# Sources of a deformable convolution from a pixel-major DRAM scratch, and the steps between two stages spread over three engines

**Trace summary.** How to read it: one execution, slowest core, us unless ns; L and a number is a source line. 1 busy time by engine, 2 the same in 40 slices (tenths; PEclk the granted TensorE clock), 3 DMA queues, 4 the chain that set the end, 5 groups by cost and what they waited for, 6 DMA issues and landing times.

```text
span 560.9 us, 7920 instructions; the slowest of 8 cores (558.1 to 560.9 us)
## 1 busy us (share of the span) xinstructions
PE 488.7 (87%) x2512; PEld 313.0 (56%) x2512; DVE 362.8 (65%) x815; ACT 347.0 (62%) x805; POOL 191.5 (34%) x404
## 2 busy tenths in 40 slices
PE   0598999999576997899999999999998999999980
PEld 0343334555375344567666674555676767877660
DVE  3402377999877789977656986534566666666414
ACT  1265523343131015999888986756898999999623
POOL 1000004686763177656333633212221443222000
PEclk9999999999976997999999999999999999999995
DMA  8566634050000000000000000000000002000003
GB/s 238 151 148 160 153 80 114 23 117 29 5 1 2 2 13 12 1 3 0 1 0 2 0 2 3 2 14 6 6 1 1 1 1 116 2 0 2 0 1 119
DMA packets 10406, 21.46 MB, mean 38 GB/s; under 512 B 3189, under 2 KB 5257, under 8 KB 10232
## 3 DMA queue, kind: packets, MB, share of 16 engines
q1 hardware_dynamic: 10360, 20.89, 14.3%
HBM read 5.27 MB, written 3.21 MB: 15 GB/s over the span
## 4 chain that ended last, share of the span: by engine, by line
PE 53%; ACT 15%; DVE 13%; issue 8%; SPq 5%; DMA 2%; POOL 2%; ACTq 0%; POOLq 0%; DVEq 0%
PE pair L1592 10%; PE pair L1603 9%; PE pair L1631 6%; PE pair L1576 6%; ACT pair L998 6%; SPq L754 5%; PE pair L1559 4%; PE pair L1523 4%; PE pair L1560 3%; ACT S L1002 3%; ACT sampled L976 3%; PE pair L1614 3%; DVE x L1275 2%; DVE S L1335 2%; DMA x<-in_x 2%
## 5 line engine op out<-in xcount | busy, mean ns | idle before, releaser
L998 ACT ACTIVATE pair<-pair 121x560 f32<-121x560 f32 (+1 forms) x180 | 125.1, 695 | 31.3 <-PE pair L1631 30.6
L1335 DVE SCALAR_TENSOR_TENSOR S<-pair,S 121x280 f32<-121x280 f32 (+1 forms) x180 | 86.5, 481 | 72.4 <-ACT S L1002 70.8
L1592 PE MATMUL pair<-S,gT 121*128 121x225 f32 (+3 forms) x416 | 131.5, 400 | 1.4 <-DVE S L1345 0.5
L1603 PE MATMUL pair<-sampled,def_w 128*128 128x280 f32 (+2 forms) x378 | 123.3, 414 | 0.9 <-ACT sampled L976 0.9
L976 ACT ACTIVATE sampled<-pair 128x225 f32<-128x225 f32 (+2 forms) x208 | 84.8, 409 | 14.6 <-PE pair L1592 13.5
L1226 DVE SCALAR_TENSOR_TENSOR xp<-pair,gw,vp 128x448 f32<-128x448 f32 x119 | 77.7, 676 | 12.0 <-PE pair L1560 10.8
L1002 ACT ACTIVATE S<-pair 121x280 f32<-121x280 f32 (+1 forms) x180 | 79.8, 443 | 0.1
L1603 PEld LDWEIGHTS pair<-sampled,def_w 128*128 128x128 f32 x378 | 69.3, 189 | 15.5 <-ACT sampled L976 2.1
L1592 PEld LDWEIGHTS pair<-S,gT 121*128 121x128 f32 x416 | 67.7, 190 | 16.1 <-ACT sampled L976 6.1
L832 POOL TENSOR_TENSOR y_im<-y_im,xp 128x448 f32<-128x448 f32 x42 | 45.3, 1079 | 47.3 <-DVE xp L1232 41.6
L832 POOL TENSOR_TENSOR xp<-xp 128x448 f32<-128x448 f32 x42 | 46.0, 1096 | 31.3 <-DVE xp L1232 27.3
(11 more groups left out here) (155 smaller groups left out, 672.0 us busy)
## 6 DMA issues: line engine op xcount, KB each, us to landing
stage<-xp SPq DMA_DIRECT2D x48, 130.2 KB, 2.4
stage<-xp SPq DMA_DIRECT2D x72, 72.2 KB, 2.1
x<-in_x SPq DMA_DIRECT2D x2, 896.0 KB, 6.7
out<-d_im SPq DMA_DIRECT2D x1, 1568.0 KB, 5.4
x<-in_x SPq DMA_DIRECT2D x2, 672.0 KB, 8.3
out<-vp SPq DMA_DIRECT2D x3, 448.0 KB, 3.7
def_w<-in_def_w SPq DMA_DIRECT2D x1, 576.0 KB
sel<-in_sel SPq DMA_DIRECT2D x1, 429.6 KB
```

Source lines behind the costliest of these rows:

```text
L998: nc.scalar.activation(both, both, ACT.Abs).then_inc(ax_ready.sem, 1)
L1335: nc.vector.scalar_tensor_tensor(to, bank[2 * (q % 2) + 1][0:SRC, 0:columns(q // TAPS)], -1.0, to, ALU.add, ALU.mult).then_inc(p_ready.sem, 1)
L1592: mm(bank[BANKS["sample", i, k][0][0]][:, 0:nt * SIZE[b] * SIZE[j]], gT[:, j, :], s_of(i)[:, t0:t0 + nt, :, START[j]:START[j] + SIZE[j]], ...
L1603: last = mm(bank[BANKS["conv", i, p][0][0]][:, 0:n], def_w[:, t, :], samples_of(i)[:, t, at:at + n], start=t == 0, stop=t == TAPS - 1)
```

**Old kernel.**

| stretch of core 4, us | what runs | PE busy | DVE busy | ACT busy | POOL busy | granted PE clock |
|---|---|---|---|---|---|---|
| 100 to 140 | taps of image 0, first half of image 1 | 39.65 | 36.96 | 16.58 | 27.64 | 1.00 |
| 140 to 180 | end of the taps, attention, x1, norm | 25.73 | 33.03 | 8.72 | 24.34 | 0.74 |
| 180 to 195 | offset convolution, tap weights of image 1 | 14.21 | 10.52 | 0.00 | 1.40 | 1.00 |
| 240 to 280 | bands beside taps of image 1 | 38.92 | 27.94 | 38.09 | 21.20 | 1.00 |
| 280 to 320 | bands, attention and x1 of image 1 | 37.36 | 29.28 | 34.63 | 16.21 | 1.00 |
| 360 to 400 | bands, offset convolution of image 1 | 39.14 | 20.29 | 27.64 | 9.92 | 1.00 |
| 440 to 480 | bands | 39.54 | 25.65 | 37.95 | 16.01 | 1.00 |
| 480 to 520 | bands | 39.19 | 26.36 | 37.89 | 8.86 | 1.00 |

**Reference program.**

```python
# x: (16, 128, 56, 56) float32
def _L0_conv_ref(x, ...):                       # x here is the group-normed input
    k = relu(bn(conv(x, ke_w, groups=8, 3x3)))
    w = conv1x1(relu(bn(conv1x1([x, k] interleaved, em1_w, groups=2))), em2_w, groups=2) + em2_bias
    w = gn(w, gn_g, gn_b, 16)                   # 16 groups of 9 taps, at each pixel
    v = bn(conv1x1(x, c1_w, groups=2))
    y = (patches3x3(v) * repeat(w, 8)).sum(over 9 taps)
    y = relu(bn(y))
    gap = (y + k).mean((2, 3))
    a = softmax(relu(bn(gap @ se1)) @ se2, over 2)
    return y * a[0] + k * a[1]

def _L1_conv_ref(x, ...):                       # x here is group-normed too
    offset = conv3x3(x, offset_w) + offset_b    # 18 channels: (dy, dx) for each tap
    samp = bilinear samples of x at (tap position + offset), zero outside
    out = einsum('bkhwc,ock->bohw', samp, weight)
    return relu(gn(out, 32 groups) * gamma + beta)

x = x + _L0_conv_ref(_gn(x), ...)
x = x + _L1_conv_ref(_gn(x), ...)
```

**Change tried.** Sources: once for each image, 28 transposes in 7 groups turn the normed x1 into pixel-major form; ScalarE (image 0) or VectorE (image 1) copies each group out of PSUM, and a DMA stores it to a scratch in DRAM. Each band then loads its 10 windows straight into one of two `gT` buffers by 11 DMAs. Window copies, the transposes of each band and their PSUM copies are gone, and so samples may use more PSUM banks. Between the tap-weight stage and the offset convolution: ScalarE makes two thirds of `diag`, the high parts of the weights and the second part of the offsets; the first tap waits for the first third of the weights; image 0's x1 is made by TensorE for chunks 1, 3, 5 (`ident`, and `ident` scaled by a0, a1) and by VectorE alone for the others; the last chunk of the taps has four pair sums on VectorE instead of two; `keep_clock` (idle matmuls) shrinks from 30 and 18 to 0 and 5.

```diff
-WIN_GROUPS = -(-TILES // WIN_TILES)
+PIX_GROUPS = SLOW_GROUPS
+PIX_SRC = SLOW_ROWS * PADW
...
-PAIR_FIRST, PAIR_SECOND = (1, 3), (2, 4)
-PAIR_ADDED = (3, 5)
-ADDS = TAPS - 1 - len(PAIR_FIRST)
+PAIRS, LAST_PAIRS = ((1, 2, 3), (3, 4, 5)), ((1, 2, 3), (3, 4, 5), (5, 6, 7), (7, 8, 8))
+ADDS = TAPS - 1 - len(PAIRS)
...
+BY_PE = (1, 3, 5)
...
-    out += [("w_moments", 0), *k[0:4], ("w_mean", 0), ("w_var", 0), ("w_scale", 0), ("diag", 0, 0), *c1(1, 0), *k[4:6]]
-    out += [("rows", 0, 0), ("diag", 0, 1), ("weights", 0, 0), *k[6:8], ("rows", 0, 1), ("diag", 0, 2), ("weights", 0, 1)]
-    out += [*c1(1, 1), ("rows", 0, 2), ("weights", 0, 2), *em1(1, 0), ("h_low", 1, 0)]
-    rest = []
+    out += [("w_moments", 0), *k[0:4], ("w_mean", 0), ("w_var", 0), ("w_scale", 0), *[("diag", 0, p) for p in range(3)]]
+    out += [("c1", 1, 0), *k[4:6], *[("rows", 0, p) for p in range(3)], ("weights", 0, 0), ("weights", 0, 1), ("w_low", 0, 0)]
+    out += [("weights", 0, 2), ("w_low", 0, 1), ("w_low", 0, 2), ("v", 1, 0), *k[6:8]]
+    rest = [*em1(1, 0), ("h_low", 1, 0), *c1(1, 1)]
...
-    out += [("logits", 0), ("exp", 0), ("att", 0), ("keep_clock", 30)]
-    out += [("x1_sum", 0, i) for i in range(CHUNKS + 2)]
-    out += [("x1_moments", 0), ("x1_mean", 0), ("keep_clock", 18), ("x1_scale", 0)]
+    out += [("logits", 0), ("exp", 0), ("att", 0), ("x1_diag", 0)]
+    out += [("x1_mm", 0, c) for c in BY_PE]
+    for c in range(0, CHUNKS, 2):
+        out += [("x1_dve", 0, c)]
+        out += [("x1_dve", 0, c - 1)] if c else []
+    out += [("x1_moments", 0), ("x1_mean", 0), ("keep_clock", 5), ("x1_scale", 0)]
...
         if u < BESIDE_OFF:
-            out += [("rows", 1, u), ("weights", 1, u)]
-        else:
-            beside_off = steps - BESIDE_OFF
-            out += early[(u - BESIDE_OFF) * len(early) // beside_off:(u + 1 - BESIDE_OFF) * len(early) // beside_off]
+            out += [("rows", 1, u), ("weights", 1, u), ("w_low", 1, u)]
+        elif u % 2:
+            beside_off = (steps - BESIDE_OFF + 1) // 2
+            v = (u - BESIDE_OFF) // 2
+            out += early[v * len(early) // beside_off:(v + 1) * len(early) // beside_off]
+        if BESIDE_OFF <= u < BESIDE_OFF + PIX_GROUPS:
+            out += [("pixels", 0, u - BESIDE_OFF)]
...
+    for k in range(PIX_GROUPS):
+        at(done + 3 + (k + 7) // TAPS, (k + 7) % TAPS, ("pixels", 1, k))
...
-        free = CHUNKS - EARLY <= step < CHUNKS - EARLY + 3 or step > CHUNKS - EARLY + 6
-        banks = (4, 5, 7) if free and use[0] == "sample" else (4, 5)
+        done = CHUNKS - EARLY
+        banks = (4, 5)
+        if use[0] == "sample":
+            banks += (6,) if done <= step < done + 3 or step > done + 4 else ()
+            banks += (7,) if done <= step < done + 3 or step > done + 6 else ()
...
+            def store_pixels(n):
+                for k in range(PIX_GROUPS):
+                    sp.wait_ge(pix_read.sem, pix_read.value(n, k + 1))
+                    first = k * WIN_TILES * PIX_SRC
+                    sp.dma_start(dram["pixels"][n, first:first + WIN_TILES * PIX_SRC, :].rearrange("(u p) c -> p u c", u=WIN_TILES),
+                                 pixels(n, k)).then_inc(pix_stored.sem, 16)
+            def load_sources(g):
+                d, s = divmod(g, TILES)
+                if s == 0:
+                    sp.wait_ge(pix_stored.sem, pix_stored.value(d + 1, 0))
+                if g >= 2:
+                    sp.wait_ge(slot_mm.sem, SLOT["sample", g - 2, last_piece(band_of(g - 2), TILES - 1)] + 1)
+                y = TSTEP * ORDER[s]
+                image = dram["pixels"][d].rearrange("(h w) c -> h w c", w=PADW)
+                for wx in range(WIN):
+                    sp.dma_start(gT_of[g % 2][wx:SRC:WIN, :, :], image[y:y + WIN, 1 + wx:1 + wx + TSTEP * (TILES - 1) + 1:TSTEP, :]
+                                 ).then_inc(sources_in[g % 2].sem, 16)
...
+            load_coords(0)
+            store_pixels(0)
+            move_offsets(0, 0, parts_of[0], R_of[0])
+            load_sources(0)
+            move_offsets(0, 1, parts_of[0], R_of[0])
+            for g in range(1, BANDS):
...
+                load_sources(g)
...
-                for j in range(len(group(k))):
-                    last = pool.tensor_copy(
-                        win[:, w % 2, j * SRC:(j + 1) * SRC].rearrange("p (r w) -> p r w", w=WIN),
-                        xp1_of[d][:, y:y + WIN, x + TSTEP * j:x + TSTEP * j + WIN])
...
+            def w_diag(n, part):
+                if part == 1:
+                    act.wait_ge(gw_ready.sem, n + 1)
+                for t in range(3 * part, 3 * part + 3):
+                    last = nc.scalar.activation(diag[:, t, :], ident[:], ACT.Copy, scale=gw[:, 0, t:t + 1])
+                last.then_inc(diag_ready.sem, 1)
+            def weights_high(n, part):
+                act.wait_ge(small_read.sem, SMALL["rows", n, part] + 1)
+                nc.scalar.activation(inv_hi[:, 3 * part:3 * part + 3, :], w_full[:, part % 2], ACT.Copy).then_inc(w_first.sem, 1)
...
+            def x1_keep(n, c):
+                i = BY_PE.index(c)
+                act.wait_ge(x1_mm.sem, i + 1)
+                nc.scalar.activation(chunk(x_of[n], c), bank[BANKS["x1_mm", n, c][0][0]][:, 0:CPX], ACT.Copy).then_inc(x1_kept.sem, 1)
...
+                if n == 0:
+                    act.wait_ge(off_rest.sem, off_rest.value(n, i + 1))
+                    nc.scalar.activation(parts[0:rows, 1, i, :], rests_of[0][0:rows, i, :], ACT.Copy).then_inc(off_mid.sem, 1)
+            def read_pixels(n, k):
+                act.wait_ge(pix_mm.sem, pix_mm.value(n, k + 1))
+                nc.scalar.activation(pixels(n, k), bank[BANKS["pixels", n, k][0][0]][0:PIX_SRC, :].rearrange(
+                    "p (u c) -> p u c", c=C), ACT.Copy).then_inc(pix_read.sem, 1)
...
-            def sources(g, k):
...
+            def x1_dve(c):
+                x = x_of[0]
+                if c in BY_PE:
+                    dve.wait_ge(x1_kept.sem, BY_PE.index(c) + 1)
+                    last = nc.vector.bn_stats(st[:, c, :], chunk(x, c))
+                else:
+                    i = c // 2
+                    nc.vector.scalar_tensor_tensor(chunk(x, c), chunk(y_of[0], c), att[:, 0:1], chunk(x, c), ALU.mult, ALU.add
+                                                   ).then_inc(x1_half.sem, 1)
+                    dve.wait_ge(x1_half.sem, i + 1)
+                    nc.vector.scalar_tensor_tensor(chunk(x, c), chunk(k_of[0], c), att[:, 1:2], chunk(x, c), ALU.mult, ALU.add
+                                                   ).then_inc(x1_ready.sem, 1)
+                    dve.wait_ge(x1_ready.sem, i + 1)
+                    last = nc.vector.bn_stats(st[:, c, :], chunk(x, c))
...
+                if u < TAPS:
+                    pe.wait_ge(w_ready.sem, w_ready.value(n, TAP_ORDER[p] // 3 + 1))
                 if u == 0:
-                    pe.wait_ge(w_ready.sem, w_ready.value(n, 3))
...
+            def x1_sums(n, c):
+                bank_free("x1_mm", n, c)
+                place = bank[BANKS["x1_mm", n, c][0][0]][:, 0:CPX]
+                mm(place, ident[:], chunk(x_of[n], c), start=True, stop=False)
+                pe.wait_ge(att_diag.sem, 1)
+                mm(place, diag[:, 0, :], chunk(y_of[n], c), start=False, stop=False)
+                pe.wait_ge(att_diag.sem, 2)
+                mm(place, diag[:, 1, :], chunk(k_of[n], c), start=False, stop=True).then_inc(x1_mm.sem, 1)
...
-                pe.wait_ge(win_read.sem, WIN_GROUPS * i + j // WIN_TILES + 1)
-                mm(bank[BANKS["sample", i, k][0][0]][:, 0:nt * SIZE[b] * SIZE[j]], gT[:, j, :],
+                if k == 0:
+                    pe.wait_ge(sources_in[i % 2].sem, sources_in[i % 2].value(i // 2 + 1, 0))
+                mm(bank[BANKS["sample", i, k][0][0]][:, 0:nt * SIZE[b] * SIZE[j]], gT_of[i % 2][:, j, :],
...
-            def transposes(g, k):
...
+            def pixels_first(n, k):
+                bank_free("pixels", n, k)
+                if k == 0:
+                    pe.wait_ge(xp1_ready.sem, xp1_ready.value(n + 1, 0))
+                place = bank[BANKS["pixels", n, k][0][0]]
+                for u in range(WIN_TILES):
+                    at = PADW + PIX_SRC * (WIN_TILES * k + u)
+                    last = nc.tensor.transpose(place[0:PIX_SRC, C * u:C * (u + 1)],
+                                               xp1_of[n][:].rearrange("p h w -> p (h w)")[:, at:at + PIX_SRC], ident[:])
+                last.then_inc(pix_mm.sem, 1)
```

More of the change, by code:

```diff
@@ L174, with pairs_of, second_of, added_at @@
 TAP_ORDER = (0, 5, 6, 7, 8, 1, 2, 3, 4)
-PAIR_FIRST, PAIR_SECOND = (1, 3), (2, 4)
-PAIR_ADDED = (3, 5)
-ADDS = TAPS - 1 - len(PAIR_FIRST)
+PAIRS, LAST_PAIRS = ((1, 2, 3), (3, 4, 5)), ((1, 2, 3), (3, 4, 5), (5, 6, 7), (7, 8, 8))
+ADDS = TAPS - 1 - len(PAIRS)
+IMAGE_ADDS = (CHUNKS - 1) * ADDS + TAPS - 1 - len(LAST_PAIRS)
+IMAGE_PAIRS = (CHUNKS - 1) * len(PAIRS) + len(LAST_PAIRS)
+def pairs_of(c):
```

(108 more changed lines are left out.)

164 lines of the change are left out of this document (81 added, 83 removed).

**Forecast.** Bounds: a serial chain mostly on VectorE from tap weights to offset convolution, and TensorE in the bands, ScalarE close behind. 8.5 us less in the chain plus 8 in the bands make 16.5 less: 546 us, range 536 to 556.

**Effect.** The kernel needs nearly the same time, 0.48% less.

The changed kernel took 560.04 us (median of 6 runs, 558.53 to 560.94) beside 562.81 us before: ratio 0.9952, 95% interval 0.9940 to 0.9965. That is 2.7 us faster, where 16 were forecast, and it lies outside the forecast range. In what follows a difference "by the ratios" is the difference of two ratios to the kernel before, each taken from runs made together with it, times 562.8 us.

What follows compares the result with a forecast made beforehand.

Steps and rivals of the forecast that it cites:

- 8.5 less between the tap weights and the first `S`: Serial chain mostly on VectorE, tap weights to offset convolution: savings at taps, x1 and idle matmuls, less offset-stage additions, sum 8.5 us less.
- nothing for the loads of the bands' sources: Band loads: 9.4 us of packets and 6.5 us of issues, both under a band's 15.6 us, with two buffers.
- Slower by slow packets: 512-byte packets or queue issues take twice as long: band load 18.8 us, each band waits 3, about 609 us; slower 0.07.
- The bands: 8 us less: Transposes and gT copies hold some 24 us of the chain; ScalarE not relieved, image 1's transposes return, so 8 us less.
- First tap 2.5 us earlier: First tap at 82 instead of 84.6 us, by the split and waiting for only the first third of the weights.
- End of the taps 2.4 us less: Last chunk of the taps: two of four GpSimd sums of about 1.2 us remain, so 2.4 us less.
- x1 4 us less: Making x1 takes 8.4 instead of 11 us and starts 2 earlier; counted as 4 less, as TensorE's part may come late.
- idle matmuls 3.3 us less with 1 us given back: Idle matmuls ending 3.3 us after the norm is ready: that goes, but about 1 us returns as a lower clock.
- Offset stage 2.6 us more: Offset stage gains 28 transposes (3.6 us) and loses 1 us of splitting.

**Why the prediction was wrong.**

Forecast were 546 us (536 to 556), 16.5 us less than before: 8.5 less between the tap weights and the first `S` (the interpolation weights of the first band), 8 less in the bands, and nothing for the loads of the bands' sources. Measured were 560.0 us, 2.7 less.

**The main cause: loads stood in line behind things that they didn't need.** The forecast asked whether SyncE's queue is fast enough for a band (11 issues of 0.59 us and 9.4 us of packets, both under a band's 15.6 us) and found that it is, so it put the loads at nothing. The rate was indeed enough: an issue took 0.78 us, so a band's loads hold the queue for 9 us. Missed was the order. SyncE issues in the order of the program, and in it, between image 0 and image 1, stand seven stores and 21 offset moves whose data come late, the last store's at 354.0 us and the second moves' at 392.3 us. The ninth band's loads, whose buffer was free at about 340.5 us, began at 354.7 and ended at 365.7 us; the eleventh band's, whose buffer was free at about 392, began behind 6.7 us of moves, at 399.1 us. Both came too late for the samples: TensorE waited 7.9 us for them, its clock was lower for a while behind each wait, and the four steps around there took 81.4 us instead of 71.7. With only the order of that queue changed, and the same DMAs, they took 69.8 us, and the kernel 548.9 instead of 560.0 us: ratio to before 0.9774 instead of 0.9952. So the order cost 10 us. The Trainium skill, in DMA: Bandwidth & Descriptors, under Anatomy of one DMA — SWDGE (gpsimd) path, says that semaphore waits are made by the issuing sequencer before dispatch and never by the DMA engines. By that sentence, a load behind a wait isn't even handed over; the trace agrees: the first of the ninth band's loads is issued at 354.69 us, right behind the last store, issued at 354.02.

The order is not the whole of the 14 us between 546 and 560. The stretch between tap weights and first `S` gave 1.2 us instead of 8.5, another 7 us, and the rest of the bands gave about 3 us more than forecast, which hid part of both. That the kernel with the queue mended took 548.9 us, inside the forecast range, is therefore partly luck.

**Slower by slow packets.** The strongest way to a slower kernel was said to be a load that takes twice as long, so that every band waits 3 us and the kernel takes 609 us. It did not come: the added packets took 27 ns of an engine each, where the forecast's basis was 124 ns. The danger was looked for in the right place, the loads, but as a rate instead of an order.

**The bands: 8 us less.** The mechanism was right, and the size too small. Where sources come in time, steps 0 to 7 lost 3.3 us and the stretch from step 12 to the last `S` 7.1 us. With the queue mended the parts were 3.1, 1.9 (steps 8 to 11) and 6.2 us, 11.2 in all. The new limit is the forecast one, ScalarE, busy 39.84 of 40 us from 480 to 520 us, where it was 37.89 before. Taking the added PSUM bank back changed the late bands by only 0.3 us, so the gain is not the bank's. How it splits over the transposes, the VectorE copies and the GpSimd copies was not separated.

**First tap 2.5 us earlier.** It came 4.0 us earlier after the statistics, but the step from there to the end of the taps failed: the products took 6.7 us longer, so that the last one came 2.8 us later after the statistics than before. In the kernel before, TensorE used the waits of the tap weights for image 1's `em1` and `c1`; the change moves them beside the taps, where TensorE is busy 40 of 40 us (100 to 140 us), and was busy 39.65 before. With this work put back ahead of the taps, but in a row behind the weights, the time from the statistics to the last product was 79.6 us against 79.3, and the kernel took 560.2 us, so the move itself gains nothing. On cores that kept full clock the products took 69.6 us with that work beside them and 63.4 with it ahead, so 6.2 of the 6.7 us are this work. The rest is the clock: on three of the eight cores it was at its lower level for a part of the last 10 us (granted 0.67 on core 5 from 145 to 150 us, where core 4 had 1.00 before), and the products took 70.8 us there. What sets it off stays open: TensorE waited 1.0 us for VectorE's low part of `h` just before, but so it did on cores whose clock stayed full. No run put the work back into the waits where it had been.

**End of the taps 2.4 us less.** The way from the last product to the mean became 2.0 us shorter. Of the two added pair sums on VectorE one comes ahead of the last product and delays it by 0.5 us, so 1.5 us are left.

**x1 4 us less, idle matmuls 3.3 us less with 1 us given back.** x1 was 3.2 us shorter (the forecast's seven times 0.94 + 0.54 us are 10.4, not 11, but the trace has 11.0 from the first sum to the last statistic), and statistics to first offset matmul 2.7 us: both were near their size. The clock's price was mis-sized: with TensorE kept busy until the norm was ready, the offset convolution took 33.4 instead of 35.4 us and the kernel 557.2 instead of 560.0 us, so it cost about 2 us, not 1. Not in the forecast at all were 0.9 us more from the mean to the attention weights: on core 5 VectorE waited 0.87 us there for the group sums of image 1's tap-weight statistics, where it had no such wait before.

**Offset stage 2.6 us more** (3.6 for the transposes, 1 less for the split). `off` became 2.6 us longer and the way on to the first `S` 0.4 us longer. That this is near the forecast is luck: 2.0 of it are the clock, so transposes and split together cost 1 us.

Summed up, the stretch from the statistics to the first `S` lost 1.2 us instead of 8.5: its parts shrank by 11.9 us in four places, and 10.6 us came back, mostly in the tap products (6.7) and in `off` (2.6).

**What to carry to other kernels.**

When loads move to a queue that others use, write the queue down in order, with the time when each item's wait ends, and look for the item that stands behind a late one; a rate that fits on average says nothing about this. A late load costs more than its wait, as the clock of TensorE was lower for a while behind it. Where an engine is busy all the time, an earlier start of what it feeds gains nothing: find where the work goes that used to fill the wait. And ahead of a long stretch of matmuls, keep TensorE busy up to the moment when its data are ready, not for a round number of idle matmuls.

**What the runs showed of the hardware.**

- A store of 232 KB to DRAM held SyncE's queue for 0.27 us (median of image 1's, which came some 2.8 us apart), but for 2.7 us (median, up to 5.0) when they were issued back to back; seven in a row held it 17.6 us. Loads of 55 KB took 0.78 us each, and the last one landed 2.5 us after its issue.
- Small packets were cheap: the 33,172 that the change added took 27 ns of one DMA engine each, where the average before was 124 ns at 2.0 KB each (20.89 MB in 10,360). The bands' loads, 1,210 packets and 11 issues each, never held up a band except where they stood behind something else.
- Two waits of TensorE of 2.4 us each, before x1's mean and from there to its norm, with 1.4 us of idle matmuls between them, were enough for a granted clock of 0.56 from 175 to 180 us (core 5) and matmuls of the offset convolution that took 1.72 instead of 0.89 us a group. All eight cores had it. With the second wait filled, three had it, for at most the first 1.6 us of the convolution.
- A fall of the clock doesn't follow from the program alone. With the same waits of 0.7 and 1.0 us near the end of the taps, three of eight cores ran on at the lower level for a while and five did not, and their products took 70.8 and 69.6 us.
